# Masked attention kernel: PE's small products in the shape of the value products, and the fold behind the transposes

## Chip, cores and metric

One core of a Trainium2 chip runs the kernel. The metric is the device time of one execution in microseconds. Names of engines: PE is TensorE (PEld its weight loads), DVE is VectorE, ACT is ScalarE, POOL is GpSimd and SP is SyncE.

## The reference

Two layers on 4096 nodes with 512 features, both behind a layer norm with ReLU and both added to their input. Layer 0 is attention under an adjacency mask:

```python
scores = jnp.einsum('hnd,hmd->hnm', q, k)          # 8 heads of 64, q scaled by 64 ** -0.5
scores = jnp.where(adj > 0, scores, NEG_FILL)      # 4096 x 4096, NEG_FILL = -9e15
attn = jax.nn.softmax(scores, axis=-1)
out = jnp.einsum('hnm,hmd->hnd', attn, vv)
```

Layer 1 sums the features of each node's first 64 neighbours, and passes them and the node's own features through two linear maps with leaky ReLU. All of it is float32.

## The kernel before

`build` runs four phases: `attention_inputs` (layer norm, queries turned and stored), `attention`, `linear` and `neighbours`. The change lies in `attention` and in the constants that it uses.

A **step** is one head and 256 rows of queries (STEPS = 128 of them). It is cut into four **cycles** (512 in all, numbered k = 0 to 7 in a loop body of two steps). A cycle scores two tiles of 32 queries against all 4096 keys. The keys lie in RANGES = 4 ranges of 1024, and range r goes to partitions 32r to 32r + 31, so a tile of scores fills `ps[:, m]`: 128 partitions (4 ranges x 32 queries), 2 banks of 512 columns. One engine program is written out per engine; each works through its part of a cycle in a fixed order, and semaphores join them.

PE in a cycle, in this order:
1. `scores` (L369), for m = 0 and m = 1: 8 products each. One uses 64 rows and 32 columns of the array, so eight tiles of the array work side by side. m = 1 waits for `s_max`, as `ps[:, 1]` also takes the small products below.
2. In one cycle of four (k = 1, 5): the **fold** (L392), two products with 128 x 128 of `o_sb` as weights and `fold` (two identities above each other) as moving operand, which add the two half sums of the output.
3. Four transposes (L401) of the last quarter of two tiles of exponentials of two cycles before, on 128 x 128 of the array.
4. A burst of eight value products (L425), of 128 rows and 64 columns: two column halves side by side.
5. In one cycle of four (k = 2, 6): eight products for the **row sums** (L437), which bring the partial sums of the four ranges onto the query rows. 64 x 32, two moving columns.
6. Eight products for the **maxima** (L448): `own_max` holds each range's row maxima in a column of its own, and the products with `delta` (identities of 32 below each other) bring them onto all partitions. 64 x 32, four moving columns. It waits for `s_own_max`.

Each fp32 product is two rows of the trace, a transpose is one; so the maxima are 16 rows a cycle, and the same count of weight loads.

DVE in a cycle: `masked` for m = 0 and 1 (L673, called at `s_msk`: adds the mask and takes the row maximum), `own_max` (L494), a transpose of 32 x 32 blocks (L502), `nmax` (L505, reads what the maxima products wrote), behind it at k = 2, 6 `den` (L510) and `rden` (L514), and a second transpose. In the first eight loop bodies it also converts two steps' adjacency to masks (L147), one half block per cycle.

ACT in a cycle: two exponentials with row sums (L553), a copy of the transposed quarter (L560), and once in a step a copy of the output (L545) and the scaled result (L567). SP loads masks and queries and stores results, POOL loads heads.

```python
pe.wait_ge(s_own_max, n + 1)
passed(pe, s_pe_passed)
for r in range(RANGES):
    for half in range(2):
```

Of the kernel before, what the change touches and what calls it, by code (L numbers as in the profile page):

```python
# [6 lines left out]
F32 = mybir.dt.float32  # L7
# [3 lines left out]
ALU = mybir.AluOpType  # L11
ACT = mybir.ActivationFunctionType
AX = mybir.AxisListType

P = 128
# [3 lines left out]
DH = D // H  # L19
NB = N // P  # L20
RB = 2
ROWS = RB * P
RANGES = 4
QT = P // RANGES
# [3 lines left out]
TPB = TILES // RB  # L28
# [14 lines left out]
O_LAG = V_LAG + BURSTS  # L43
# [53 lines left out]
def shared_tensors(nc, ctx, weights):  # L97
    c = Tensors()

    def sb(name, shape, dt):  # L100
        return ctx.enter_context(nc.sbuf_tensor(name, shape, dt))

    def sem(name):
        return ctx.enter_context(nc.semaphore(name))


    c.k_st = [sb(f"k_st{e}", [P, RANGES, KW], F32) for e in range(2)]
    c.v_st = [sb(f"v_st{e}", [P, BLOCKS, DH], F32) for e in range(2)]

    c.mask = [sb(f"mask{k}", [P, N], BF16) for k in range(MPP)]  # L110

    c.adj_raw = weights[:, :, :, :].bitcast(BF16).rearrange("p b k c -> p b (k c)")
    c.ident = sb("ident", [P, P], F32)
    c.fold = sb("fold", [P, DH], F32)
    c.delta = sb("delta", [P, QT], F32)
    c.s_ident = sem("s_ident")
    c.masks = MaskSteps(c, sem)
    return c
# [39 lines left out]
def attention_inputs(nc, ctx, c, x, adj, x2t, v, q_scr, mask_scr):  # L158
# [37 lines left out]
    with nc.Block() as block:  # L196
# [65 lines left out]
        @block.gpsimd  # L262
        def _(pool):
            pool.memset(c.ident[:, :], 0.0).then_inc(c.s_ident, 1)
            pool.wait_ge(c.s_ident, 1)
            pool.affine_select(out=c.ident[:, :], in_=c.ident[:, :], compare_op=ALU.not_equal, fill=1.0,
                               base=0, pattern=[[-1, P]], channel_multiplier=1).then_inc(c.s_ident, 1)

            for t in range(2):
                masks.load(pool, adj, t, t)  # L270
            pool.memset(c.fold[:, :], 0.0).then_inc(c.s_ident, 1)
            pool.memset(c.delta[:, :], 0.0).then_inc(c.s_ident, 1)
            for n, (tile, width, base) in enumerate([(c.fold, DH, 0), (c.fold, DH, -DH)]
                                                    + [(c.delta, QT, -QT * r) for r in range(RANGES)]):
                pool.wait_ge(c.s_ident, 4 + n)
                pool.affine_select(out=tile[:, :], in_=tile[:, :], compare_op=ALU.not_equal, fill=1.0,
                                   base=base, pattern=[[-1, width]], channel_multiplier=1).then_inc(c.s_ident, 1)
            for t in range(2, PRE_MASKS + 2):
                pool.wait_ge(masks.s_conv, 2 * (t - 1))
                masks.load(pool, adj, t, t)  # L280
            pool.wait_ge(s_k0, 32)
            pool.wait_ge(s_v0, 16)
# [18 lines left out]
def attention(nc, ctx, c, adj, x2t, v, q_scr, mask_scr, att_scr, layer_1):  # L301
# [3 lines left out]
    def sb(name, shape, dt=F32):  # L305
        return ctx.enter_context(nc.sbuf_tensor(name, shape, dt))
# [4 lines left out]
    def sem(name):  # L311
# [8 lines left out]
    o_sb = sb("o_sb", [P, 2, ROWS])  # L320
    att_sb = sb("att_sb", [P, 2, RB, DH])
    cmax = sb("cmax", [P, 2, 2])
    own = sb("own", [P, 2])
    own_max = sb("own_max", [P, 2, 2, 2])
    nmax = sb("nmax", [P, 2, 2])
    rsum = sb("rsum", [P, 2, TILES])
    den = sb("den", [P, 2, RB])
    rden = sb("rden", [P, 2, RB])

    ps = psum("ps", [P, 2, 2, KW])  # L330
    pt = psum("pt2", [P, 2, TB, P])
    po = psum("po", [P, 2, KW])

    s_qk, s_msk, s_own_max, s_col, s_max, s_exp, s_xt, s_t, s_pt, s_pv, s_o, s_sum, s_den, s_fold, s_rden, s_att = (
        sem(f"s_{n}") for n in ("qk", "masked", "own_max", "columns", "max", "exp", "x_turned", "t", "pt", "pv",
                                "o", "sum", "den", "fold", "rden", "att"))
    s_own = sem("s_own")
    s_q = [sem(f"s_q{a}") for a in range(2)]
    s_k = [sem(f"s_k{e}") for e in range(2)]
# [19 lines left out]
    with nc.Block() as block:  # L359
        @block.tensor  # L360
        def _(pe):
# [11 lines left out]
            def cycle(p, k, e, head=None):  # L373
# [7 lines left out]
                    scores(2 * n, s, a, 2 * w, 0, e)  # L381
                u, old, _, v, summed = cycle_at(p, k, SUM_LAG + 1)
                if summed and v == 0:
                    pe.wait_ge(s_den, old + 1)
                if there:
                    ge(pe, s_max, n)
                    scores(2 * n + 1, s, a, 2 * w + 1, 1, e)
                u, s, a, w, done = cycle_at(p, k, O_LAG)
                if done and w == 0:
                    pe.wait_ge(s_o, s + 1)  # L390
                    for b in range(RB):
                        last = pe.matmul(po[:, a, b * P:b * P + DH], o_sb[:, a, b * P:(b + 1) * P], c.fold[:, :],  # L392
                                         start=True, stop=True)
                    last.then_inc(s_fold, 1)
                u, s, a, w, turning = cycle_at(p, k, T_LAG)
                if turning:
                    pe.wait_ge(s_exp, 2 * u + 2)
                    ge(pe, s_pt, u)
                    for m in range(2):
                        for y in range(TB):  # L400
                            last = pe.matmul(pt[:, m, y, :], pr[a][:, 2 * w + m, XW + y * P:XW + (y + 1) * P],  # L401
                                             c.ident[:, :], is_transpose=True, start=True, stop=True)
                    last.then_inc(s_t, 1)
                for w in range(BURSTS):
                    _, s, a, first, adding = cycle_at(p, k, V_LAG + w)
                    if not adding or first:
# [22 lines left out]
                if summing and w == 0:  # L429
                    pe.wait_ge(s_exp, TILES * s + TILES)  # L430
                    n = cycle_at(p, k, 0)[0]
                    pe.wait_ge(s_msk, 2 * n + 2 if not isinstance(n, int) else min(2 * n + 2, TILES * STEPS))
                    passed(pe, s_pe_passed)
                    for j in range(TPB):
                        for half in range(2):
                            dims = slice(half * DH, (half + 1) * DH)
                            last = pe.matmul(ps[QT * j:QT * j + QT, 1, half, DH:DH + RB], c.delta[dims, :],  # L437
                                             rsum[dims, a, :].rearrange("p (b j) -> p b j", j=TPB)[:, :, j],
                                             start=True, stop=True)
                    last.then_inc(s_sum, 1)  # L440
                n, _, _, _, there = cycle_at(p, k, 0)
                if there:
                    pe.wait_ge(s_own_max, n + 1)
                    passed(pe, s_pe_passed)
                    for r in range(RANGES):
                        for half in range(2):
                            dims = slice(half * DH, (half + 1) * DH)
                            last = pe.matmul(ps[QT * r:QT * r + QT, 1, half, 0:4], c.delta[dims, :],  # L448
                                             own_max[dims, k % 2, :, :].rearrange("p m g -> p (m g)"),
                                             start=True, stop=True)  # L450
                    last.then_inc(s_col, 1)

            for p in range(2):
# [20 lines left out]
        def _(dve):  # L474
            def cycle(p, k, converting=False):
                n, s, a, w, there = cycle_at(p, k, 0)
                if there:
# [7 lines left out]
                    for m in range(2):  # L485
# [5 lines left out]
                            .then_inc(s_msk, 1)  # L491

                    dve.wait_ge(s_msk, 2 * n + 2)
                    dve.tensor_tensor(own_max[:, k % 2, :, :], cmax[:, k % 2, :].unsqueeze(2).to_broadcast([P, 2, 2]),  # L494
                                      own[:, :].unsqueeze(1).to_broadcast([P, 2, 2]), ALU.mult)\
                        .then_inc(s_own_max, 1)
                u, _, older, v, before = cycle_at(p, k, 1)
                for m in range(2):
                    if before:
                        columns = pr[older][:, 2 * v + m, 0:XW]  # L500
                        dve.wait_ge(s_exp, 2 * u + m + 1)
                        dve.transpose(columns, columns).then_inc(s_xt, 1)  # L502
                    if there and m == 0:
                        dve.wait_ge(s_col, n + 1)
                        dve.tensor_reduce(nmax[:, k % 2, :], ps[:, 1, :, 0:4].rearrange("p h (m g) -> p m h g", g=2),  # L505
                                          AX.XY, ALU.max, negate=True).then_inc(s_max, 1)
                    _, s, a, w, summed = cycle_at(p, k, SUM_LAG)
                    if m == 0 and summed and w == 0:
                        dve.wait_ge(s_sum, s + 1)
                        dve.tensor_reduce(den[:, a, :], ps[:, 1, :, DH:DH + RB].rearrange("p h b -> p b h"),  # L510
                                          AX.X, ALU.add).then_inc(s_den, 1)
                        dve.wait_ge(s_den, s + 1)
                        ge(dve, s_att, s - 1)
                        dve.reciprocal(rden[:, a, :], den[:, a, :]).then_inc(s_rden, 1)  # L514
                t = PRE_MASKS + k // 2
                if converting and (not isinstance(p, int) or MPP * p + t < NB):
                    if not isinstance(p, int) or MPP * p + t >= MPP:
# [2 lines left out]
            dve.memset(own[:, :], 0.0).then_inc(s_own, 1)  # L520
            dve.wait_ge(s_own, 1)
            for r in range(RANGES):
                dve.memset(own[QT * r:QT * r + QT, r % 2:r % 2 + 1], 1.0).then_inc(s_own, 1)
            dve.wait_ge(s_own, 1 + RANGES)
            for p in range(2):
                for k in range(CPP):
# [603 lines left out]
```

## Time and profile before

| | |
|---|---|
| runs (3) | 3387.66, 3393.78 (median), 3394.77 us |
| the profiled execution | 3393.17 us, span 3391.5 us, mean granted clock 0.982 |
| PE busy | 3195.7 us (94%) |
| DVE busy | 2963.8 us (87%) |
| ACT busy | 1947.5 us (57%) |
| POOL busy | 155.4 us (5%) |

A row of a group gives the line, the engine, the operation, output and input, shape and count, then the busy time, the mean of one in ns, and the time that the engine sat idle just before such instructions with what ended it. In a shape, `64*32` is the part of the array (rows*columns) that a product uses. A row of the timeline begins with the start in us and the time to the last end; matmuls overlap each other, so starts, not lengths, tell how far apart they are. "issue" is time in which the engine waited for nothing that the profile shows.

### The profile page before, as it was taken

How to read it: one execution, taken by the hardware profiler on the slowest of the kernel's cores; microseconds unless marked ns; L12 is line 12 of the kernel's file. 1: busy time of each engine (PE TensorE's matmuls, PEld its weight loads, DVE VectorE, ACT ScalarE, POOL GpSimd, SP SyncE). 2: the span in 40 equal slices, each digit the busy share in tenths (PEclk: the TensorE clock that was granted, in tenths of full speed). 3: DMA queues.
4: the chain of work that ended last, by engine and by line, in shares of the span. 5: the costliest groups of instructions: out<-in, count | busy, mean ns of one | idle time of the engine just before them, and what ended most of it. 6: DMA issues, size and time to landing. Idle time of an engine off the chain costs nothing. (4 is left out here: it accounts for less than half of the span.)

```text
span 3391.5 us, 103555 instructions
## 1 busy us (share of the span) xinstructions
PE 3195.7 (94%) x40192; PEld 1755.4 (52%) x40192; DVE 2963.8 (87%) x5309; ACT 1947.5 (57%) x3380; POOL 155.4 (5%) x293
## 2 busy tenths in 40 slices
PE   2799999999999999999999999999998999699999
PEld 1344445444455454454454544545544444588887
DVE  4799999999999999899999989999997666789996
ACT  2566666666666666566666656666665222355553
POOL 1122100000000000000000000000000000111110
PEclk9899999999999999999999999999999999799999
DMA  8899943334334333433343343333332332798886
GB/s 232 221 214 219 259 145 114 120 124 146 113 117 147 123 121 112 138 116 121 123 147 112 119 134 122 122 119 115 120 121 68 98 110 79 143 182 178 180 179 129
DMA packets 312496, 475.19 MB, mean 140 GB/s; under 512 B 184384, under 2 KB 225344, under 8 KB 282688
## 3 DMA queue, kind: packets, MB, share of 16 engines
q1 hardware_dynamic: 280000, 389.61, 36.7%
q0 software_dynamic: 31696, 81.81, 12.4%
q10 hardware_dynamic: 688, 2.10, 0.2%
q8 instruction: 93, 1.52, 0.2%
q14 instruction: 19, 0.16, 0.0%
HBM read 406.32 MB, written 67.11 MB: 140 GB/s over the span
## 5 line engine op out<-in xcount | busy, mean ns | idle before, releaser
L553 ACT ACTIVATE pr<-pr,nmax 128x1024 f32<-128x1024 f32 x1024 | 1168.3, 1142 | 682.4 <-DVE nmax L505 678.0
L673 DVE CUSTOM_DVE_ANT_0 pr<-ps,mask 128x1024 f32<-128x1024 f32 x1024 | 1212.3, 1221 | 99.6 <-PE ps L369 63.0
L369 PE MATMUL ps<-k_st,q_st 64*32 64x512 f32 x16384 | 1013.4, 598 | 53.4 <-issue 42.8
L502 DVE STREAM_TRANSPOSE pr<-pr 128x768 f32<-128x768 f32 x1024 | 989.8, 969 | 0.6 <-ACT pr L553 0.6
L425 PE MATMUL po<-pr,v_st 128*64 128x256 f32 x6144 | 747.8, 385 | 1.1 <-issue 0.7
L425 PEld LDWEIGHTS po<-pr,v_st 128*64 128x64 f32 x6144 | 407.3, 136 | 231.8 <-issue 65.2
L369 PEld LDWEIGHTS ps<-k_st,q_st 64*32 64x32 f32 x16384 | 301.2, 105 | 328.2 <-issue 309.2
L1085 PE MATMUL p_o<-y_hi,keep_t 128*128 128x512 f32 x1024 | 402.4, 393 | 37.5 <-ACT keep_t L1043 37.5
L1085 PE MATMUL p_o<-y_lo,keep_t 128*128 128x512 f32 x1024 | 401.4, 392 | 0.0
L401 PEld LDWEIGHTS pt<-ident,pr 128*128 128x128 f32 x2048 | 222.2, 144 | 325.0 <-ACT pr L553 317.6
L560 ACT ACTIVATE pt_sb<-pt 128x512 f32<-128x512 f32 x512 | 300.7, 587 | 77.6 <-PE pt L401 76.6
L401 PE MATMUL pt<-ident,pr 128*128 128x128 f32 x2048 | 330.3, 284 | 0.3 <-issue 0.3
L998 DVE TENSOR_TENSOR_SCAN keep<-edge 128x4096 bf16<-128x4096 bf16 x32 | 278.1, 8691 | 42.5 <-ACT edge L707 18.6
L1043 ACT ACTIVATE keep_t<-turned 128x1024 fp32r<-128x1024 bf16 x128 | 135.9, 1062 | 210.8 <-PE p_o L1085 185.7
L425 PE MATMUL po<-pt_sb,v_st 128*64 128x256 f32 x2048 | 249.2, 385 | 0.0
L1085 PEld LDWEIGHTS p_o<-y_hi,keep_t 128*128 128x128 f32 x1024 | 194.2, 190 | 80.6 <-ACT keep_t L1043 40.0
L896 PE MATMUL pl<-weights,ht 128*128 128x512 f32 x512 | 228.7, 600 | 0.0
L1085 PEld LDWEIGHTS p_o<-y_lo,keep_t 128*128 128x128 f32 x1024 | 194.2, 190 | 40.5
L553 ACT ACTIVATION_READ_ACCUMULATOR pr<-pr,nmax 128x1 f32 x1024 | 191.1, 187 | 0.0
L448 PEld LDWEIGHTS ps<-own_max,delta 64*32 64x32 f32 x8192 | 98.1, 104 | 167.5 <-issue 165.6
L425 PEld LDWEIGHTS po<-pt_sb,v_st 128*64 128x64 f32 x2048 | 135.7, 136 | 77.0 <-issue 21.4
L896 PEld LDWEIGHTS pl<-weights,ht 128*128 128x128 f32 x512 | 95.4, 191 | 110.2 <-issue 108.6
(76 smaller groups left out, 1650.0 us busy)
## 6 DMA issues: line engine op xcount, KB each, us to landing
mask<-mask_scr SPq DMA_DIRECT2D x224, 1024.0 KB, 5.0
weights<-in_adj POOLq DMA_DIRECT2D x128, 256.0 KB, 7.2
mask_scr<-mask SPq DMA_DIRECT2D x64, 512.0 KB, 4.6
weights<-mask_scr POOLq DMA_DIRECT2D x128, 256.0 KB, 6.2
q_st<-q_scr SPq DMA_DIRECT2D x256, 64.0 KB, 4.5
xs<-in_x SPq DMA_DIRECT2D x4, 2048.0 KB, 27.9
q_scr<-qt SPq DMA_DIRECT2D x32, 256.0 KB, 7.5
att_scr<-att_sb SPq DMA_DIRECT2D x128, 64.0 KB, 4.5
```

Source lines behind the costliest of these rows:

```text
L369: last = pe.matmul(ps[QT * r:QT * r + QT, m, half, :], q_st[dims, a, QT * j:QT * j + QT], c.k_st[e][dims, r, :], start=True, stop=True)
L401: last = pe.matmul(pt[:, m, y, :], pr[a][:, 2 * w + m, XW + y * P:XW + (y + 1) * P], c.ident[:, :], is_transpose=True, start=True, stop=True)
L425: last = pe.matmul(po[half * DH:(half + 1) * DH, a, 0:ROWS], values[:, BK * w + x + half, :], moving, start=w == 0 and x == 0, stop=w == B ...
L448: last = pe.matmul(ps[QT * r:QT * r + QT, 1, half, 0:4], c.delta[dims, :], own_max[dims, k % 2, :, :].rearrange("p m g -> p (m g)"), start ...
L502: dve.transpose(columns, columns).then_inc(s_xt, 1)
L553: act.activation(pr[a][:, j, :], pr[a][:, j, :], ACT.Exp, bias=nmax[:, (k - 1) % 2, m:m + 1], accum_out=rsum[:, a, j:j + 1]).then_inc(s_ex ...
L560: act.activation(pt_sb[:, a, 2 * w:2 * w + 2, :, :], pt[:, :, :, :], ACT.Copy).then_inc(s_pt, 1)
L673: return dve.tensor_tensor_reduce(out=out, in0=scores, in1=mask, scale=1.0, scalar=LOWEST, op0=ALU.add, op1=ALU.max, accum_out=top)
L896: last = pe.matmul(dst[:, b, :], ht[:, b, k, :], weights[:, n, k, :], start=k == 0, stop=k == KB - 1)
L998: dve.tensor_tensor_scan(keep[:, b, :], edge[b][:, :], edge[b][:, :], -float(KEEP), ALU.add, ALU.min).then_inc(s_seen, 1)
L1043: act.activation(keep_t[:, g % 2], turned[:, g * G:(g + 1) * G, :], ACT.Copy).then_inc(s_kt, 1)
L1085: last = pe.matmul(p_o[:, i, :], keep_t[:, g % 2, m, :], y[:, G * g + m, :], start=(g == 0 and m == 0 and s == 0), stop=(g == NG - 1 and m ...
```

## The change

- The maxima are two products per cycle in place of eight: all 128 rows, 64 columns (a column half), eight moving columns. `own` and `own_max` get a column for each range (four, not two), and the weights are `side[:, 64:128]`.
- The row sums are four products in place of eight, 128 rows and 64 columns, two moving columns: for each column half two that accumulate, with weights `side[:, 0:64]` and `side[:, 32:96]`. The sum is complete in PSUM, so `den` with its semaphore is gone; `rden` is taken from PSUM, and PE's wait for `s_den` becomes one for `s_rden`.
- `side` replaces `delta`: four quarters of 32 columns, of which 0, 2 and 3 are identities below each other and 1 is zero. POOL builds it ahead of attention with 12 selections instead of 4.
- The fold is four products of 128 rows and 64 columns in place of two of 128 x 128, and stands behind the transposes, ahead of the value products.

Lines where the diff goes on elsewhere are marked.

```diff
-    c.delta = sb("delta", [P, QT], F32)
+
+    c.side = sb("side", [P, RANGES * QT], F32)
...
-            pool.memset(c.delta[:, :], 0.0).then_inc(c.s_ident, 1)
-            for n, (tile, width, base) in enumerate([(c.fold, DH, 0), (c.fold, DH, -DH)]
-                                                    + [(c.delta, QT, -QT * r) for r in range(RANGES)]):
+            pool.memset(c.side[:, :], 0.0).then_inc(c.s_ident, 1)
+            quarters = [c.side[:, QT * g:QT * g + QT] for g in (0, 2, 3)]
+            for n, (tile, width, base) in enumerate([(c.fold[:, :], DH, 0), (c.fold[:, :], DH, -DH)]
+                                                    + [(quarter, QT, -QT * r) for quarter in quarters
+                                                       for r in range(RANGES)]):
...
-    own = sb("own", [P, 2])
-    own_max = sb("own_max", [P, 2, 2, 2])
+    own = sb("own", [P, RANGES])
+    own_max = sb("own_max", [P, 2, 2, RANGES])
...
-    den = sb("den", [P, 2, RB])
...
-                    pe.wait_ge(s_den, old + 1)
+                    pe.wait_ge(s_rden, old + 1)
...
-                u, s, a, w, done = cycle_at(p, k, O_LAG)
-                if done and w == 0:
-                    pe.wait_ge(s_o, s + 1)
-                    for b in range(RB):
-                        last = pe.matmul(po[:, a, b * P:b * P + DH], o_sb[:, a, b * P:(b + 1) * P], c.fold[:, :],
-                                         start=True, stop=True)
-                    last.then_inc(s_fold, 1)
                 u, s, a, w, turning = cycle_at(p, k, T_LAG)
                 if turning:
                     pe.wait_ge(s_exp, 2 * u + 2)
@@ -401,6 +396,15 @@
                             last = pe.matmul(pt[:, m, y, :], pr[a][:, 2 * w + m, XW + y * P:XW + (y + 1) * P],
                                              c.ident[:, :], is_transpose=True, start=True, stop=True)
                     last.then_inc(s_t, 1)
+                u, s, a, w, done = cycle_at(p, k, O_LAG)
+                if done and w == 0:
+                    pe.wait_ge(s_o, s + 1)
+                    for b in range(RB):
+                        for half in range(2):
+                            q = b * P + half * DH
+                            last = pe.matmul(po[half * DH:(half + 1) * DH, a, b * P:b * P + DH],
+                                             o_sb[:, a, q:q + DH], c.fold[:, :], start=True, stop=True)
+                    last.then_inc(s_fold, 1)
...
-                    for j in range(TPB):
+                    for j in range(2):
                         for half in range(2):
-                            dims = slice(half * DH, (half + 1) * DH)
-                            last = pe.matmul(ps[QT * j:QT * j + QT, 1, half, DH:DH + RB], c.delta[dims, :],
-                                             rsum[dims, a, :].rearrange("p (b j) -> p b j", j=TPB)[:, :, j],
-                                             start=True, stop=True)
+                            last = pe.matmul(ps[half * DH:(half + 1) * DH, 1, 0, 2 * RANGES:2 * RANGES + RB],
+                                             c.side[:, QT * j:QT * j + DH],
+                                             rsum[:, a, :].rearrange("p (b j) -> p b j", j=TPB)[:, :, 2 * half + j],
+                                             start=j == 0, stop=j == 1)
...
-                    for r in range(RANGES):
-                        for half in range(2):
-                            dims = slice(half * DH, (half + 1) * DH)
-                            last = pe.matmul(ps[QT * r:QT * r + QT, 1, half, 0:4], c.delta[dims, :],
-                                             own_max[dims, k % 2, :, :].rearrange("p m g -> p (m g)"),
-                                             start=True, stop=True)
+                    for half in range(2):
+                        last = pe.matmul(ps[half * DH:(half + 1) * DH, 1, 0, 0:2 * RANGES], c.side[:, DH:2 * DH],
+                                         own_max[:, k % 2, :, :].rearrange("p m r -> p (m r)"),
+                                         start=True, stop=True)
...
-                    dve.tensor_tensor(own_max[:, k % 2, :, :], cmax[:, k % 2, :].unsqueeze(2).to_broadcast([P, 2, 2]),
-                                      own[:, :].unsqueeze(1).to_broadcast([P, 2, 2]), ALU.mult)\
+                    dve.tensor_tensor(own_max[:, k % 2, :, :], cmax[:, k % 2, :].unsqueeze(2).to_broadcast([P, 2, RANGES]),
+                                      own[:, :].unsqueeze(1).to_broadcast([P, 2, RANGES]), ALU.mult)\
...
-                        dve.tensor_reduce(nmax[:, k % 2, :], ps[:, 1, :, 0:4].rearrange("p h (m g) -> p m h g", g=2),
-                                          AX.XY, ALU.max, negate=True).then_inc(s_max, 1)
+                        dve.tensor_reduce(nmax[:, k % 2, :],
+                                          ps[:, 1, 0, 0:2 * RANGES].rearrange("p (m r) -> p m r", r=RANGES),
+                                          AX.X, ALU.max, negate=True).then_inc(s_max, 1)
...
-                        dve.tensor_reduce(den[:, a, :], ps[:, 1, :, DH:DH + RB].rearrange("p h b -> p b h"),
-                                          AX.X, ALU.add).then_inc(s_den, 1)
-                        dve.wait_ge(s_den, s + 1)
                         ge(dve, s_att, s - 1)
-                        dve.reciprocal(rden[:, a, :], den[:, a, :]).then_inc(s_rden, 1)
+                        dve.reciprocal(rden[:, a, :], ps[:, 1, 0, 2 * RANGES:2 * RANGES + RB]).then_inc(s_rden, 1)
...
-                dve.memset(own[QT * r:QT * r + QT, r % 2:r % 2 + 1], 1.0).then_inc(s_own, 1)
+                dve.memset(own[QT * r:QT * r + QT, r:r + 1], 1.0).then_inc(s_own, 1)
```

PE's rows in the steady loop, from the cycle with the fold (k = 1) to the scores of k = 3. L61 and ISA rows are waits, REGISTER_ALU counts a semaphore's value on. Before:

```order
L369 MATMUL ps<-k_st,q_st 32x512 x16
L390 REGISTER_ALU
L392 MATMUL po<-fold,o_sb 128x64 x2
L397 ISA
L401 MATMUL pt<-ident,pr 128x128 x4
L411 ISA
L425 MATMUL po<-pr,v_st 64x256 x8
L443 REGISTER_ALU
L448 MATMUL ps<-own_max,delta 32x4 x8
L61 ISA
```

The same place in the changed kernel:

```order
L371 MATMUL ps<-k_st,q_st 32x512 x16
L392 ISA
L396 MATMUL pt<-ident,pr 128x128 x4
L401 REGISTER_ALU
L405 MATMUL po<-fold,o_sb 64x64 x4
L415 ISA
L429 MATMUL po<-pr,v_st 64x256 x8
L447 REGISTER_ALU
L450 MATMUL ps<-own_max,side 64x8 x2
L61 ISA
```

The fold went from between scores and transposes to between transposes and value products, and the products from there to the end of the cycle all have 64 columns.

PE one cycle on (k = 2), with the row sums, before:

```order
L425 MATMUL po<-pr,v_st 64x256 x8
L432 REGISTER_ALU
L437 MATMUL ps<-rsum,delta 32x2 x8
L443 REGISTER_ALU
L448 MATMUL ps<-own_max,delta 32x4 x8
```

and in the changed kernel:

```order
L429 MATMUL po<-pr,v_st 64x256 x8
L436 REGISTER_ALU
L440 MATMUL ps<-rsum,side 64x2 x4
L447 REGISTER_ALU
L450 MATMUL ps<-own_max,side 64x8 x2
```

Nothing moved here; the products are half and a quarter as many.

## Rows read from the trace of the kernel before

**Rows 1.** Windows: busy us (count) of PE, PEld, DVE, ACT, POOL; clock, DMA share, GB/s.

```profile
110.00:432.00 322.00, 302.53 (x4560) 150.13 (x4560) 310.05 (x595) 194.87 (x359) 60.49 (x111) 0.98 0.93 222
432.00:2600.00 2168.00, 2129.91 (x32628) 1075.73 (x32628) 2003.47 (x3800) 1386.44 (x2570) 10.75 (x18) 1.00 0.36 123
```

**Rows 2.** Waits of PE and DVE from 432 to 2600: total us, times, longest.

```profile
PE ps L369 <- issue: 37.3, 57, 6.7
DVE pr L673 <- PE ps L369: 55.5, 86, 7.7
DVE nmax L505 <- PE ps L448: 44.4, 129, 0.7
```

**Rows 3.** Waits of PE in the first 64 cycles, 110 to 432.

```profile
PE ps L448 <- DVE own_max L494: 13.4, 25, 2.2
```

**Rows 4.** Timeline of PE, k = 1 (with the fold), from the maxima before it.

```profile
1501.53 0.27 PE L448 MATMUL ps<-own_max,delta 64*32 64x4 f32 x16
1501.76 1.95 PE L369 MATMUL ps<-k_st,q_st 64*32 64x512 f32 x32
1503.64 0.66 PE L392 MATMUL po<-fold,o_sb 128*128 128x64 f32 x4
1504.13 0.61 PE L401 MATMUL pt<-ident,pr 128*128 128x128 f32 x4
1504.67 1.95 PE L425 MATMUL po<-pr,v_st 128*64 128x256 f32 x16
```

**Rows 5.** Timeline of PE, k = 2 (with the row sums).

```profile
1506.77 1.95 PE L369 MATMUL ps<-k_st,q_st 64*32 64x512 f32 x32
1508.65 0.66 PE L401 MATMUL pt<-ident,pr 128*128 128x128 f32 x4
1509.24 1.95 PE L425 MATMUL po<-pr,v_st 128*64 128x256 f32 x16
1511.12 0.27 PE L437 MATMUL ps<-rsum,delta 64*32 64x2 f32 x16
1511.34 0.27 PE L448 MATMUL ps<-own_max,delta 64*32 64x4 f32 x16
```

**Rows 6.** PE at the end of a burst: windows from 1501.25 and from 1501.5.

```profile
1501.00 0.60 PE L425 MATMUL po<-pt_sb,v_st 128*64 128x256 f32 x4
1501.22 0.39 PE L425 MATMUL po<-pt_sb,v_st 128*64 128x256 f32 x2
```

**Rows 7.** Weight loads: of the fold; of a burst's first two pairs.

```profile
1503.64 0.52 PEld L392 LDWEIGHTS po<-fold,o_sb 128*128 128x128 f32 x4 [0.84 <-issue]
1504.67 0.20 PEld L425 LDWEIGHTS po<-pr,v_st 128*64 128x64 f32 x4 [0.17 <-issue]
```

**Rows 8.** Timeline of DVE, k = 2 and the start of k = 3.

```profile
1508.11 1.22 DVE L673 CUSTOM_DVE_ANT_0 pr<-ps,mask 128x1024 f32<-128x1024 f32 x1
...
1510.52 0.16 DVE L494 TENSOR_TENSOR own_max<-cmax,own 128x4 f32<-128x4 f32 x1
...
1511.70 0.17 DVE L505 TENSOR_REDUCE nmax<-ps 128x2 f32<-128x8 f32 x1
1511.81 0.16 DVE L510 TENSOR_REDUCE den<-ps 128x2 f32<-128x4 f32 x1
1512.01 0.17 DVE L514 RECIPROCAL rden<-den 128x2 f32<-128x2 f32 x1
1512.09 0.96 DVE L502 STREAM_TRANSPOSE pr<-pr 128x768 f32<-128x768 f32 x1
1512.97 1.22 DVE L673 CUSTOM_DVE_ANT_0 pr<-ps,mask 128x1024 f32<-128x1024 f32 x1
...
1515.37 0.16 DVE L494 TENSOR_TENSOR own_max<-cmax,own 128x4 f32<-128x4 f32 x1
...
1516.35 0.16 DVE L505 TENSOR_REDUCE nmax<-ps 128x2 f32<-128x8 f32 x1
1516.42 0.97 DVE L502 STREAM_TRANSPOSE pr<-pr 128x768 f32<-128x768 f32 x1
```

**Rows 9.** The group of the maxima products, whole kernel.

```profile
L448 PE MATMUL ps<-own_max,delta 64*32 64x4 f32 x8192 | 138.4, 179 | 14.6 <-DVE own_max L494 13.4 <-issue 0.8
```

More of the change, by code:

```diff
@@ L271, in _ @@
             pool.memset(c.fold[:, :], 0.0).then_inc(c.s_ident, 1)
-            pool.memset(c.delta[:, :], 0.0).then_inc(c.s_ident, 1)
-            for n, (tile, width, base) in enumerate([(c.fold, DH, 0), (c.fold, DH, -DH)]
-                                                    + [(c.delta, QT, -QT * r) for r in range(RANGES)]):
+            pool.memset(c.side[:, :], 0.0).then_inc(c.s_ident, 1)
[3 more added lines that the diff above has]
+                                                       for r in range(RANGES)]):
                 pool.wait_ge(c.s_ident, 4 + n)
-                pool.affine_select(out=tile[:, :], in_=tile[:, :], compare_op=ALU.not_equal, fill=1.0,
+                pool.affine_select(out=tile, in_=tile, compare_op=ALU.not_equal, fill=1.0,
                                    base=base, pattern=[[-1, width]], channel_multiplier=1).then_inc(c.s_ident, 1)
@@ L332, in attention @@
     po = psum("po", [P, 2, KW])
-    s_qk, s_msk, s_own_max, s_col, s_max, s_exp, s_xt, s_t, s_pt, s_pv, s_o, s_sum, s_den, s_fold, s_rden, s_att = (
+    s_qk, s_msk, s_own_max, s_col, s_max, s_exp, s_xt, s_t, s_pt, s_pv, s_o, s_sum, s_fold, s_rden, s_att = (
         sem(f"s_{n}") for n in ("qk", "masked", "own_max", "columns", "max", "exp", "x_turned", "t", "pt", "pv",
-                                "o", "sum", "den", "fold", "rden", "att"))
+                                "o", "sum", "fold", "rden", "att"))
     s_own = sem("s_own")
```

## The prediction

> **What bounds the kernel now.** I read the stretches first. Attention runs from 110 to about 2603 us, in two parts. In its first 64 cycles, where DVE also converts masks, DVE is busy 310.05 of 322 us; in the other 448 it is PE, 2129.91 of 2168 us, against 2003.47 for DVE and 1386.44 for ACT [rows 1]. The busy time of overlapping matmuls proves little by itself, so the list of waits decides. From 432 to 2600 us PE waits for no other engine: its only entry is 37.3 us of "issue" ahead of the scores, mostly at the loop's branch. DVE waits for PE in two places, 55.5 us for scores and 44.4 us for the maxima [rows 2]. In the first 64 cycles it is the other way about, PE waits 13.4 us for `own_max` [rows 3].
>
> So in 448 cycles PE sets the pace, and what counts is the distance between the starts of its groups. In the cycle k = 2 scores to transposes is 1508.65 - 1506.77 = 1.88 us, transposes to value products 0.59, value products to the next small product 1.88 [rows 5]; with 0.23 from maxima to scores, 1501.53 to 1501.76 [rows 4], an ordinary cycle is 4.58 us. Here is what I use of its inside:
> - Pairs of a burst start 0.22 apart (1501.00 to 1501.22), but behind the last pair the maxima start after 0.31 [rows 4, 6]. The 0.09 beyond the pair's own stream is what a change of the array's division costs.
> - The 16 rows of the maxima are all started within about 0.10 (0.27 to the last end, less some 0.17 for one); the scores follow 0.13 behind the last [rows 4, 9]. Both have the same 64*32 tiles, so this 0.13 is no change of division but the wait on `s_masked` and the issue of new loads behind it.
> - Weight loads of 128 columns come 0.11 apart (0.52 for four, 0.19 for one). Of a burst two column halves load side by side, and the next pair of loads starts 0.06 behind the first, while products run: four loads take 0.20, one takes 0.14 [rows 7].
> - DVE in one cycle, without a wait: masking to `own_max` 2.40 (1512.97 to 1515.37), to `nmax` 0.98, to the second transpose 0.07, to the next masking 0.88: 4.33 us [rows 8]. It has 0.25 to spare against 4.58.
>
> **The change part by part.**
>
> *Maxima, every cycle.* Before, from the last pair of value products to the scores: 0.31 + 0.23 = 0.54. After, the maxima have the division of the value products, so they start 0.22 behind the last pair if their first loads are issued ahead. For that `own_max` must be ready: it ends at 1510.68, 3.91 behind the scores' start at 1506.77, and the last pair starts 4.04 behind it (1.88 + 0.59 + 1.88 less 0.31), so it just is [rows 5, 8]. Two products are four rows in two pairs, the second 0.06 behind (the pitch of the loads). Then come the scores, now with a change of division and with the same wait as before. I take the two as going on at once, and the longer decides: 0.13. Both are time in which the engine's pipe runs empty, and the value products too have a wait ahead of them at a change of division, yet start 0.07 before the last transpose ends (1504.67, 1504.13 + 0.61) [rows 4], as the maxima start 0.08 before the last value product ends. Sum 0.22 + 0.06 + 0.13 = 0.41, a gain of 0.13. The count of divisions changed in an ordinary cycle stays three; one moves behind a wait that was there. Ends: with 0.09 on top of the 0.13 the gain is 0.04; with the second pair nearly beside the first and the scores 0.10 behind it is 0.19, still below what DVE allows. 448 x 0.13 = **-58 us**.
>
> Eight products of 64 x 4 cost 0.10 in all [rows 4, 9]. The Trainium skill, page TensorEngine Tiling (Array Packing), Performance Considerations, speaks of about 60 cycles of overhead for each matmul however few columns it has; at 2.4 GHz (the clock is granted at 1.00 there) that is an estimate of 0.025 us a row, 0.40 for 16 rows, and by it 12 rows fewer would give 0.30 a cycle, which DVE's floor cuts to 0.25, so some -110 us for this term in place of -58. The trace has 16 rows in 0.10, so it disagrees, and I don't use it.
>
> *Row sums, one cycle of four.* Before, 0.22 (1511.12 to 1511.34) [rows 5]. After, eight rows in four pairs: 3 x 0.06 to the last, then 0.13 for the wait on `s_own_max` as ahead of the scores; and behind it the maxima's loads are not issued ahead, so their second pair comes at 0.11, 0.05 later. 0.18 + 0.13 + 0.05 - 0.22 = +0.14. Between 0 (wait hidden) and +0.20. 112 x 0.14 = **+16 us**.
>
> *Fold, one cycle of four.* Before it costs 1.03 (1503.64 to 1504.67) less 0.59 (1508.65 to 1509.24) = 0.44 [rows 4, 5]: four loads of 128 columns at 0.11. After, it has the division of the value products, and takes over the change that lay between transposes and value products; four pairs at 0.06 = 0.24. Gain 0.20, between 0 (loads one by one at 0.06, 0.48) and 0.27. 112 x 0.20 = **-22 us**. It now runs some 0.6 us later in its cycle; the output's scaling on ACT waits for it one cycle on, and ACT is idle for over a third [rows 1]. The transposes come earlier and read exponentials of two cycles before.
>
> *DVE.* `den` goes, 1511.81 to 1512.01, 0.20 a step [rows 8]. In the 448 cycles this lies under PE's longer cycle and gives nothing; in the first 64 it gives 16 x 0.20 = 3 us. There DVE sits idle for 12 us in all [rows 1], so faster products add 2 at most: **-5 us**. The maxima's reduction reads eight numbers as before; `own_max` writes eight for four, with no row for it: 0 to 0.02 a cycle, under the same cover. PE's wait for `s_rden` instead of `s_den` stands ahead of the second scores, queued behind the first, 0.85 after 1511.62; `rden` ended at 1512.18 even before. Covered. Eight more selections on POOL at the start are some 3 us on an engine that then waits for DVE. Nothing.
>
> Sum: -58 + 16 - 22 - 5 = -69. From the profiled execution's 3393.17 (0.6 below the median of the runs, so no correction) that is **3324 us**. The last thing late is then still PE, at 4.45 us a cycle against DVE's 4.33; DVE's wait for the maxima in k = 1 should halve with the fold.
>
> **Rivals.**
> 1. *The change of division comes on top of the wait.* Then the scores start 0.22 behind the maxima: 448 x 0.09 = 40 us back, **3364 us**. For it: no row shows a short group ahead of both. Against: both gaps look like one empty pipe.
> 2. *All overlaps better.* 0.19 a cycle, and row sums at +0.05: -85 + 6 - 22 - 5, **3287 us**.
> 3. *DVE takes over.* PE's gain comes back as a wait for `own_max`, and only the first part's few us stay: **3390 us**. It needs a ring near 4.58; the rows give 3.91 to `own_max`, then about 0.1 to the loads, 0.12 for two pairs and 0.13 to the scores, 4.26.
> 4. *Slower: loads into rows in use wait.* If the loads of a pair wait for the products in the same 128 rows to end, the maxima start 0.39 + 0.06 behind the last pair, the second pair 0.18 + 0.06 later, the scores 0.22 on: 0.91 for 0.54, +166 us; four pairs of the fold or the row sums at 0.24 to 0.33 lose some 0.87 each in 112 cycles, +195: **about 3750 us**. It decides from where the way to the scores passes 0.57. The old products used two row groups, the new use one, so it isn't idle; but the second pair of a burst loads 0.06 behind the first while its products run for 0.4 [rows 7]. This is a rule of the Trainium skill, TensorE: Matmul & The Clock Gate, part 3, The mechanism: weight loads overlap with matmuls in flight only when the row group differs. By that rule the trace disagrees.
>
> **How the numbers follow.** Forecast 0.58, rival 1 0.20, rival 2 0.10, rival 3 0.06, rival 4 0.06 (with milder forms of it). The forecast's own bounds are 3305 to 3345. The range 3290 to 3366 takes in rival 1 and stops short of half of rival 2 and of rivals 3 and 4: 0.17 left out. Some 0.2% (7 us) is what a measurement of this kernel can tell from no change. Faster by more: 0.58 + 0.20 + 0.10 + a little of rival 3, 0.89; within: 0.05; slower: 0.06.
>
> **What would show it.** Right: last pair of value products to maxima 0.22, maxima to scores 0.19, an ordinary cycle of 4.45 us between `own_max` starts, transposes to value products about 0.83 in the fold's cycle; no `den`; DVE's wait for the maxima falls, and PE still waits for nobody. Rival 1 shows in maxima to scores of 0.28. Wrong: PE's group of the maxima waits for `own_max` for tens of us (rival 3), or rows of the new products lie 0.2 or more apart (rival 4).

## The result, and the profile after

| | before | changed |
|---|---|---|
| median of four runs | 3392.95 us (3387.66 to 3394.77) | 3266.31 us (3265.85 to 3282.28) |
| ratio, 95% interval | | 0.9635, 0.9609 to 0.9661 |
| span of the profiled execution | 3391.5 us | 3264.2 us |

The change gives 127 us (3.7%). 3324 was predicted, with 3290 as the low end of the range: the change made the kernel faster, as forecast, but the gain is nearly twice the forecast's 69 us.

The changed kernel's windows of the 64 first cycles and of most others, and its waits of PE and DVE from 422 us on:

```profile
110.00:422.00 312.00, 298.44 (x3736) 148.15 (x3727) 307.00 (x581) 194.31 (x361) 60.49 (x111) 0.98 0.97 230
422.00:2480.00 2058.00, 2026.85 (x26776) 1077.06 (x26772) 1976.82 (x3683) 1367.83 (x2566) 10.75 (x18) 1.00 0.37 129
```

```profile
PE ps L371 <- issue: 30.6, 48, 7.1
DVE pr L673 <- PE ps L371: 56.8, 165, 8.0
```

PE still waits for no engine in the long part. DVE no longer waits for the maxima (44.4 us before, [rows 2]). The timeline of PE, k = 1 with the fold and k = 2 with the row sums:

```profile
1511.11 0.24 PE L450 MATMUL ps<-own_max,side 128*64 128x8 f32 x4
1511.28 1.95 PE L371 MATMUL ps<-k_st,q_st 64*32 64x512 f32 x32
1513.15 0.66 PE L396 MATMUL pt<-ident,pr 128*128 128x128 f32 x4
1513.74 0.45 PE L405 MATMUL po<-fold,o_sb 128*64 128x64 f32 x8
1514.02 1.90 PE L429 MATMUL po<-pr,v_st 128*64 128x256 f32 x16
1515.75 0.24 PE L450 MATMUL ps<-own_max,side 128*64 128x8 f32 x4
1515.92 1.95 PE L371 MATMUL ps<-k_st,q_st 64*32 64x512 f32 x32
1517.80 0.66 PE L396 MATMUL pt<-ident,pr 128*128 128x128 f32 x4
1518.38 1.95 PE L429 MATMUL po<-pr,v_st 128*64 128x256 f32 x16
1520.16 0.35 PE L440 MATMUL ps<-rsum,side 128*64 128x2 f32 x8
1520.36 0.27 PE L450 MATMUL ps<-own_max,side 128*64 128x8 f32 x4
1520.56 0.66 PE L371 MATMUL ps<-k_st,q_st 64*32 64x512 f32 x8
```

From start to start, value products to maxima went from 1.88 to 1.78 (1518.38 to 1520.16 shows the same ahead of the row sums; behind the fold it is 1.73), and maxima to scores from 0.23 to 0.17. In the fold's cycle, the first group behind the scores to the value products went from 1.03 to 0.87 (1513.15 to 1514.02), against 0.59 without a fold. Row sums to maxima are 0.20, before 0.22 [rows 4, 5].

Where the 127 us are is told by the first and last `own_max` (511 cycles) and by the products of the last phase, which the change doesn't touch. First before, then the same kernel in another execution (e0), then changed:

```profile
L494 DVE TENSOR_TENSOR own_max<-cmax,own x512: 161/163/165, 109.9 to 2603.0; 128x4 f32<-128x4 f32 x171
L1085 PE MATMUL p_o<-y_hi,keep_t x1024: 387/389/795, 2908.2 to 3385.9; 128*128 128x512 f32 x171
```

```profile
L494 DVE TENSOR_TENSOR own_max<-cmax,own x512: 161/163/165, 109.0 to 2602.7; 128x4 f32<-128x4 f32 x171
L1085 PE MATMUL p_o<-y_hi,keep_t x1024: 387/389/796, 2907.4 to 3379.2; 128*128 128x512 f32 x171
```

```profile
L496 DVE TENSOR_TENSOR own_max<-cmax,own x512: 166/167/169, 109.2 to 2484.1; 128x8 f32<-128x8 f32 x171
L1085 PE MATMUL p_o<-y_hi,keep_t x1024: 389/389/792, 2791.3 to 3258.6; 128*128 128x512 f32 x171
```

Attention took 2493.1, 2493.7 and 2374.9 us: 118 us are the change's. The last phase took 477.7, 471.8 and 467.3, and the stretch between the two 305.2, 304.7 and 307.2. So some 8 us of the profiled difference, 10 less 2, lie behind attention. What PE waits for there, before and then changed:

```profile
PE p_o L1085 <- ACT keep_t L1043: 37.5, 5, 30.4
PE p_o L1085 <- ACT keep_t L1043: 33.8, 2, 32.8
```

Before, PE starts the phase some 2 us earlier and then waits again; its granted clock is 0.68 from 2918 to 2928 us, while the changed kernel has 1.00 from the 10 us behind its start on. Over all profiles the phase takes 467 to 468 us in nine, none of them of the kernel before, and 472 to 479 in five, both of the kernel before among them. The timed medians carry most of this too: the kernel before had 3392 to 3393 in every series, near its profile with 477.7, and seven of eight executions of the changed kernel lie between 3265.9 and 3268.0, near its profiles with 467 to 468. What decides it isn't shown, and nothing ties it to the small products.

### The profile page after: what moved, and what is told of

Its sections match the earlier page's. It is cut to its first block and busy times, and to the rows that moved or that the text cites. A ratio compares the mean times of both kernels' runs of the same rounds, so it can differ in the third digit from the quotient of the medians.

```text
span 3264.2 us, 90131 instructions
## 1 busy us (share of the span) xinstructions
PE 3085.2 (95%) x33536; PEld 1753.2 (54%) x33536; DVE 2935.1 (90%) x5181; ACT 1929.5 (59%) x3380; POOL 157.2 (5%) x301
## 3 DMA queue, kind: packets, MB, share of 16 engines
q0 software_dynamic: 31696, 81.81, 12.8%
## 5 line engine op out<-in xcount | busy, mean ns | idle before, releaser
L396 PEld LDWEIGHTS pt<-ident,pr 128*128 128x128 f32 x2048 | 215.0, 141 | 432.2 <-ACT pr L553 425.4
L371 PEld LDWEIGHTS ps<-k_st,q_st 64*32 64x32 f32 x16384 | 269.0, 105 | 328.8 <-issue 291.0
L450 PEld LDWEIGHTS ps<-own_max,side 128*64 128x64 f32 x2048 | 140.0, 136 | 75.1 <-issue 31.5
```

The costliest lines, as they stand in the source:

```text
L371: last = pe.matmul(ps[QT * r:QT * r + QT, m, half, :], q_st[dims, a, QT * j:QT * j + QT], c.k_st[e][dims, r, :], start=True, stop=True)
L450: last = pe.matmul(ps[half * DH:(half + 1) * DH, 1, 0, 0:2 * RANGES], c.side[:, DH:2 * DH], own_max[:, k % 2, :, :].rearrange("p m r -> p ...
```

## The experiments

All are timed against the kernel before on the same chip; `before` and `changed` name the kernel that was edited.

**One part alone, on before.** Three kernels take one part each over; their diffs are the parts of the change's, but that e2 and e3 keep `delta` beside `side`.

*e1, the fold.* 

> The kernel before with the fold alone changed (four products on column halves, behind the transposes). Theory A (PE alone sets the pace of the 448 cycles without mask conversion, and each gap between its groups adds up): transposes to fold 0.20, eight rows 0.23, fold to value products 0.05, so the fold costs 0.23 in place of 0.45: 112 x 0.21 = 24 us and a little from the first 64 cycles, about 3367 us. Theory B (the gain came mostly from DVE's shorter chain, den and the reduction from one bank): 0, 3393 us.

Measured 3367.43 us, ratio 0.9925 (0.9906 to 0.9944). In the profile the fold's cycle is 0.21 shorter (4.82 for 5.03 us between two `own_max`, mean without the cycles over 5.3), as theory A has it. That the whole time fits too is partly luck: attention gave 16 us, after some 6 that single long cycles took back, and the last phase 10.

*e2, the maxima.* 

> The kernel before with the maxima alone changed (two products on column halves with all rows; the reduction reads one bank; row sums and fold as before). Theory A: last pair to maxima 0.21, maxima 0.035, to scores 0.13, so 0.16 less in three cycles of four; behind the old row sums there is now a change of division, and only 0.02 is gained. 112 x 0.49 = 55 us, and some 8 from steadier gaps to the scores and the first 64 cycles: about 3330 us. Theory B: the reduction reads as many numbers as before, so nothing on DVE, 3390 us.

Measured 3312.24, ratio 0.9762 (0.9746 to 0.9779). Theory A's direction, and 18 us more than it said: 10 of them lie in the last phase (467.6 us in its profile), the rest in attention (2422.4 us between the first and last `own_max`, 71 less).

*e3, the row sums without `den`.* 

> The kernel before with the row sums alone changed (four products on column halves, accumulated; den gone, rden from PSUM; maxima and fold as before). Theory A: 0.21 + 0.15 + 0.13 (change of division) + 0.10 + 0.12 = 0.71 for 0.75 before, 112 x 0.04 = 4 us, and den under cover but for the first 64 cycles, 3 us: about 3386 us. Theory B (den's 0.2 us lies on the path): 128 x 0.2 = 26 us, 3367 us or less.

Measured 3383.57 over ten runs, ratio 0.9974 (0.9960 to 0.9987). Attention is 2490.1 us, 3 less than before, nowhere near theory B's 26: `den` lay under PE's cycle. The cycle with the row sums is 0.085 shorter (median 4.84 to 4.755), all of it in the distances of PE's groups; single long cycles took some 6 us back here as well. The rest of the timed 10 us lies in the last phase (467.8 in its profile).

The three parts save 16, 71 and 3 us of attention, 90 of 118. Some 7 of the rest come from their meeting: the cycle with the row sums (k = 2) shrinks on average by 0.05 in e2 and 0.10 in e3, but by 0.21 in the changed kernel, where both groups have the same division. Another 14 lie in single cycles of over 5.3 us in the long part. Beyond the usual time of their place these take 17.9 us before (six cycles), 24.0 in e1 (seven), 17.4 in e2 (three), 24.0 in e3 (nine) and 15.6 in the changed kernel (two). Two of them are in every kernel, 128 cycles apart, where PE's loop over two heads begins another round: PE stands still for some 7 us and the scores behind it are slow, in the changed kernel so:

```profile
1304.29 3.49 PE L371 MATMUL ps<-k_st,q_st 64*32 64x512 f32 x32 [7.06 <-issue]
```

They take 24.9 us before and 25.3 in the changed kernel, so they explain no difference between these two. What makes the others is open.

**The wait ahead of the scores.** The old maxima cost 0.23 though their 16 rows start within 0.10; the prediction took the 0.13 behind them for a wait's issue. The wait on `own_max` just ahead implies the one on `s_masked`, so this one can go without a race:

```diff
-                ge(pe, s_msk, n - 1)
-                passed(pe, s_pe_passed)
+                if m == 1:
+                    ge(pe, s_msk, n - 1)
+                if m == 1 or j == 0:
+                    passed(pe, s_pe_passed)
```

*e4, on before.* 

> The kernel before without PE's wait on the masked scores ahead of the first scores of a cycle, in three cycles of four (the wait on own_max just ahead of it implies it). Theory A1 (the 0.124 from the last row of the old maxima to the scores is the wait's issue): it falls to 0.03, 336 x 0.09 = 30 us, about 3362 us. Theory A2 (it is the array, or the loads): it stays 0.12, 3393 us.

Measured 3319.92, ratio 0.9785 (0.9768 to 0.9802): 73 us, of which 63 lie in attention (2430.3 us) and 10 in the last phase (467.7). Attention alone gives over twice what A1 said. The end of a burst in its timeline of PE:

```profile
1505.27 1.95 PE L427 MATMUL po<-pt_sb,v_st 128*64 128x256 f32 x16
1507.15 0.25 PE L450 MATMUL ps<-own_max,delta 64*32 64x4 f32 x13
1507.23 0.59 PE L371 MATMUL ps<-k_st,q_st 64*32 64x512 f32 x1
1507.23 0.17 PE L450 MATMUL ps<-own_max,delta 64*32 64x4 f32 x1
```

The scores start among the last maxima, 0.08 behind the first and not 0.23: with the same tiles on both sides they not only lose the wait but also run side by side. The edit takes out the increment of `s_pe_passed` with the wait, but in the cycle where a step begins (k = 3 to 4) the increment and the wait for queries stay. There the scores start 0.13 behind the first row of the maxima (0.22 before) and 0.03 behind the last, as A1 had it. So they run among each other only where nothing stands between.

The last pair of value products to the scores is now 0.31 + 0.08 = 0.39 us, 0.54 before and 0.21 + 0.17 = 0.38 in the changed kernel: without the wait the old maxima cost nearly as little as the new ones.

*e7, on the changed kernel, where it tells wait from change of division.* 

> The changed kernel without PE's wait on the masked scores ahead of the first scores of a cycle, in three cycles of four. Theory A (the 0.132 from the last row of the new maxima to the scores is the change of division; the wait lies inside it): nothing, 3266 us within 3. Theory B (part of it is the wait, as it was before, where leaving it out gave 73 us): 336 x 0.09 = 30 us or more, 3236 us or less.

Measured 3259.89, ratio 0.9606 (0.9588 to 0.9624). Inside the loop body maxima to scores is still 0.17, so theory A holds there: the change of division covers the wait. The 6 us come from the loop's end, which A had left out. Changed, then e7:

```profile
1524.80 0.24 PE L450 MATMUL ps<-own_max,side 128*64 128x8 f32 x4
1525.42 0.66 PE L371 MATMUL ps<-k_st,q_st 64*32 64x512 f32 x8 [0.38 <-issue]
```

```profile
1521.47 0.24 PE L452 MATMUL ps<-own_max,side 128*64 128x8 f32 x4
1521.94 0.66 PE L373 MATMUL ps<-k_st,q_st 64*32 64x512 f32 x8 [0.23 <-issue]
```

Behind the branch nothing covers the wait: 0.62 falls to 0.47, in 56 loop bodies 8 us. e7 is the fastest kernel of the study.

*e9, on before: old small products, new fold, no wait, and `own_max` awaited ahead of the row sums.* 

> The kernel before with its old small products (64 x 32 tiles), the new fold behind the transposes, no wait on the masked scores ahead of a cycle's first scores in three cycles of four, and the wait on own_max moved ahead of the row sums, so that nothing stands between row sums, maxima and scores. Theory A (what the old products cost was the wait's issue, not their number; without it they run inside the scores, whose tiles have the same shape): 4.33 to 4.42 us in the cycles without fold and row sums, as measured without the wait alone, 4.63 with the fold, 4.55 with the row sums; some 0.2 a step under the changed kernel, about 3240 us, with DVE as the bound at 4.33 in a part of the cycles. Theory B (fewer rows are needed as well): not under the changed kernel's 3266.

Measured 3286.97, ratio 0.9681 (0.9659 to 0.9702): theory A's 3240 is wrong. The cycles without fold or row sums came as it said (4.38 and 4.42 between two `own_max`), and so did the fold's (4.64), but the one with the row sums takes 4.73 to 4.76, not 4.55. There DVE goes from `nmax` to the next masking without a pause, and `den` and `rden` are on its path:

```profile
1517.22 0.17 DVE L513 TENSOR_REDUCE nmax<-ps 128x2 f32<-128x8 f32 x1
1517.31 0.15 DVE L518 TENSOR_REDUCE den<-ps 128x2 f32<-128x4 f32 x1
1517.49 0.17 DVE L522 RECIPROCAL rden<-den 128x2 f32<-128x2 f32 x1
1517.58 0.96 DVE L510 STREAM_TRANSPOSE pr<-pr 128x768 f32<-128x768 f32 x1
1518.46 1.18 DVE L681 CUSTOM_DVE_ANT_0 pr<-ps,mask 128x1024 f32<-128x1024 f32 x1
```

In 112 cycles that is some 22 of the 47 us by which A missed; the rest is not worked out. The new shapes, `den` gone with them, are worth 20 us more than fewer waits with the new fold.

**Place and shape of the fold**, on the changed kernel: *e5* puts its fold ahead of the transposes, *e6* has the old fold behind them.

> The changed kernel with its fold (four products on column halves) put back ahead of the transposes. Theory A (place counts through changes of division only: now scores to fold, fold to transposes and transposes to value products, one more than behind the transposes): the fold costs 0.23 + 0.13 = 0.36 a step in place of 0.23, 112 to 128 x 0.13 = 15 to 17 us, about 3282 us. Theory B (its place doesn't matter, only its shape): 3266 us.

> The changed kernel with the fold in its old form (two products with 128 x 128 weights), behind the transposes. Theory A: transposes to fold 0.11, four rows 0.34, fold to value products 0.13 with a change of division that was there before, so it costs 0.37 a step in place of 0.23: 16 to 18 us, about 3283 us. Theory B (shape doesn't matter, only the place behind the transposes): 3266 us.

Measured 3284.47 (0.9678, 0.9660 to 0.9696) and 3301.68 (0.9739, 0.9716 to 0.9761). Timelines of e5, then e6:

```profile
1503.88 0.45 PE L396 MATMUL po<-fold,o_sb 128*64 128x64 f32 x8
1504.26 0.66 PE L405 MATMUL pt<-ident,pr 128*128 128x128 f32 x4
1504.85 0.87 PE L429 MATMUL po<-pr,v_st 128*64 128x256 f32 x6
```

```profile
1513.21 0.66 PE L396 MATMUL pt<-ident,pr 128*128 128x128 f32 x4
1513.70 0.56 PE L403 MATMUL po<-fold,o_sb 128*128 128x64 f32 x4
1514.19 1.08 PE L427 MATMUL po<-pr,v_st 128*64 128x256 f32 x8
```

The first group behind the scores to the value products is 0.97 in e5 and 0.98 in e6, 0.87 in the changed kernel. In e5 and e6 the burst behind it is also 0.05 longer: in the changed kernel its first loads start 0.05 ahead of its first products, in these two not. So the fold costs 0.15 (e5) and 0.16 us (e6) a step more, where both theories A said 0.13 to 0.14: place and shape both count. e5's time fits; e6 is 18 us above what A said. Some 12 of them lie in its cycles at the loop's end, 5.29 us on average for 5.08; the two with the long standstill take over 15 us, not 12.5 to 12.8. Why stays open.

**Two more.** *e8, the new maxima issued twice.* 

> The changed kernel with its two products of the maxima issued twice (the second pair writes the same numbers again). Theory A (PE sets the pace; two pairs of rows more, each 0.055 behind the last by their loads, while the change of division stays): +0.11 a cycle, 448 x 0.11 = 49 us, about 3316 us. Theory B (the group lies beside DVE's work, which has 0.08 to spare at 4.41 against 4.33): 36 us less, 3280 us.

Measured 3321.98, ratio 0.9786 (0.9766 to 0.9807): 56 us more than the changed kernel, 46 in the 448 cycles and 9 in the first 64. PE sets the pace: each of the two added pairs of rows costs 0.058, in every cycle of the 448 but the last of a loop body, which takes 5.07 us as in the changed kernel (5.08).

*e10, on the changed kernel: `own_max` awaited ahead of the row sums.* 

> The changed kernel with PE's wait on own_max moved ahead of the row sums, where there are any, so that nothing stands between row sums and maxima. Theory A (the new row sums' rows are paced by their loads at 0.055 a pair, and the wait behind them is issued within that time, so the 0.13 that the prediction added for it is nowhere): row sums to maxima stays 0.052, 3266 us within 5. Theory B (a part of the wait still shows): a few hundredths of a us a step, 3 to 6 us less.

Measured 3267.33, ratio 0.9630 (0.9612 to 0.9648), beside 3267.09 of the changed kernel once more; its timeline:

```profile
1503.24 0.35 PE L443 MATMUL ps<-rsum,side 128*64 128x2 f32 x8
1503.44 0.27 PE L454 MATMUL ps<-own_max,side 128*64 128x8 f32 x4
```

Still 0.20 from row sums to maxima: behind the new row sums the wait costs nothing.

*The changed kernel again.* 

> The changed kernel once more, for a second profile and beside the run above. Attention again 2375 us between the first and the last own_max; the last phase's products somewhere between 467 and 479 us, as in the profiles so far, for the kernel before as well: 3264 to 3276 us.

Measured 3267.09, ratio 0.9628 (0.9610 to 0.9646), attention 2375.1 us, the last phase 468.

*e0, before again.* 

> The kernel before once more, for a second profile. The first one has 477.9 us in the last phase's products where four other kernels with the same last phase have 467.5 to 467.8, with 6.8 us at half clock at its start. If that is chance of an execution, this profile may show 468 and then about 3383 us; if it belongs to the kernel before, 478 again and 3393.

3386.54 us in the one execution, last phase 472, between the two values that were expected; attention is the same within 0.6. So the last phase varies from one execution of this kernel to the next. e7's profile has 479.0 there, e10's 467.5.

## Why the prediction was wrong

What bounds the 448 cycles and most of the mechanism were right: PE alone, changes of division, loads side by side. One wait was counted where none shows, and the sizes of the other terms were off, all on the same side. From the starts of the groups in both traces, mean over 448 cycles:

| term | predicted | measured | from what |
|---|---|---|---|
| maxima | -58 | -80 | 0.178 a cycle, not 0.13 |
| row sums | +16 | +1 | 0.224 to 0.233 a step, the later second pair of the maxima included |
| fold | -22 | -24 | 0.446 to 0.234 a step |
| first 64 cycles | -5 | -11 | 324.2 to 313.3 us |
| scores | 0 | -2 | 0.005 a cycle |
| last phase | 0 | -10 | not tied to the change; the stretch ahead of it gives 2 back |

- **The step that failed in kind** is the row sums' "then 0.13 for the wait on `s_own_max` as ahead of the scores". The wait had been read behind 16 rows that start within 0.10 us. The new rows come as their loads do, 0.058 from pair to pair, and the maxima follow 0.05 behind the last row. e10 takes the wait away and the 0.05 stay, so nothing of it shows; that it is issued while the loads run is the likely reason. The term is 15 of the 58 us by which the forecast missed, and the wait is 9 of them.
- **The term that was most off in size** is the maxima's, 22 us. "The two going on at once" was right: 0.133 from the last row to the scores, and e7 shows the wait inside. But value products to maxima is 0.21 for 0.22, and the second pair starts 0.03 behind the first, not 0.06, as its loads start with the first pair's products. And the gap from the last row to the scores, taken as 0.13 before, was 0.142 on average (0.12 to 0.18 by cycle) and 0.81 at the loop's end, and is 0.133 and 0.76 now. One cycle had been read for all.
- **First 64 cycles.** Of the 12 us that DVE sits idle there, 2 had been counted as gain. In the windows above 5.0 us of idle are left, so some 7 went; in the 3 us for `den` the forecast was right (310.05 to 307.00 us busy).
- **Last phase.** Nothing had been put down for it, and nothing in the change gave a reason to; its 10 us are not shown to come from the change. Without them the forecast would have been off by some 50 us.
- **Rival 1** (division on top of the wait) is refuted by the 0.17 from maxima to scores and by e7, **rival 3** (DVE takes over) by e8, where added rows still cost. In e4 a cycle came down to 4.33, just the floor that was read for DVE. **Rival 2** came nearest, with 0.19 a cycle and +0.05 a step for 0.178 and +0.01; what its 3287 lacked were mainly the first 64 cycles and the last phase. **Rival 4** is refuted by the second pair at 0.03.
- The range stopped within rival 2, though its 0.10 and the forecast's errors were of one kind: each "taken" gap was the cautious one. Errors of both signs would in part have cancelled; these added up.

The Trainium skill, TensorEngine Tiling (Array Packing), Key Properties, has changing the tiling mode drain TensorE. The trace agrees, in that the next group starts later: 0.09 beyond a stream of 256 columns [rows 4, 6], and 0.13 behind the last row of the new maxima, which has eight. e7 adds that a wait within these 0.13 is free.

## What to carry over

Measure small matmuls from start to start across their neighbours, and ask which part is rows, which a wait's issue and which a change of the array's division: here 16 rows were 0.10 of 0.54 us. Give small products the division of a neighbour and put the one change where a wait stands anyway, or drop a wait that an earlier one implies. Take a gap's mean over all cycles, not one cycle's.

## What was not expected of the hardware

Without a wait or a semaphore's increment between, products on the same tiles start among each other's rows, and 16 small rows cost 0.08 us in place of 0.23 (e4). The end of a loop body leaves PE 0.38 us of "issue", and there a wait shows in full, 0.15 us (e7).
